# A decoder layer on eight cores: ScalarE's casts of expert weights move behind the third softmax group's exp, and GpSimd's low parts follow

## The chip, the cores and the metric

The kernel runs on one Trainium2 chip, on all 8 cores, one sequence of the batch on each. The cores don't talk to each other; they read the same weights from the chip's memory. The time is the device time in microseconds of the slowest core, as the median of several runs.

## What is computed

One decoder layer of 128 tokens by 256 channels per core: `x` goes through attention, through a recurrent mixing with a context (a decayed running sum over the tokens), and through a mixture of 8 experts (one shared, 7 routed, the top 3 of them weighted). All is float32.

```python
x = x + attention(layernorm(x))        # 16 heads of 128; weights are 4-bit codes times a scale per block of 32 rows
x = x + wkv(time_decay, time_first, layernorm(x), ctx)    # y[t] = (e1*aa + e2*v) / (e1*bb + e2), sums decayed by step
x = x + ffn(layernorm(x))              # silu(x@W1[e]) * (x@Wg[e]) @ W2[e], gated, 8 experts
```

The codes and scales are multiplied on the chip (`w = codes * repeat(scales, 32)`), the softmax is over all 128 tokens, and the gate takes the top 3 of a biased softmax.

## The kernel before

The kernel has one hand-written program for each engine; semaphores tie them together. Each engine runs its instructions strictly in the order of its program, so an instruction that waits holds up everything behind it.

**Attention** runs in four groups of four heads, `g` = 0 to 3. For each group TensorE projects the queries and keys (L709), spreads the scale rows over the partitions (`spread_scales`, L696: a matmul whose PSUM result VectorE multiplies into the next weights, L483), transposes the probabilities of the group before (`probs_T`, L734), applies the output projection of the group before that (`project_out`, L752), and then makes the scores (L726), the attention of the group before (`attend`, L742) and the value projection (`project_v`, L673). VectorE adds the biases (L489 queries, L495 keys), multiplies scales into weights (L483), takes the row maxima (`softmax_max`, L501; in halves at L506 for the last group) and normalises (`softmax_norm`, L511 and L517). ScalarE makes the exponentials in place (`softmax_exp`, L366), copies the values out of PSUM (`copy_v`, L373), and the transposed probabilities (`copy_pT`, L379).

**Parts of weights.** The value projection and the experts' matmuls use weights in two parts whose sum is the float32 weight. ScalarE makes the high part by a cast (`high_part`, L355), GpSimd the low part by a subtraction (`low_part`, L287), and TensorE makes three passes over them. The parts live in a ring of 12 slots `w_s0` to `w_s11` ("h" and "l" for high and low). Slots 0 to 3 hold the value weights of the four groups at first; experts' part `l` (0 to 11, here f0 to f11) goes to slot (4 + l) modulo 12. So f0 is `w_s4h` and `w_s4l`, f7 is `w_s11h`, and f8 to f11 use slots 0 to 3 again. `w_s3h` is the value weights of the last group in attention, and f11 in the expert stage.

**Loads.** SyncE issues all 28 weight loads of 512 KB, in a fixed order: 16 for attention, then f0 to f11. They land in 14 staging buffers, so a load from number 14 on waits until the buffer's earlier weights are used: f8 waits for the output projection of group 1, the last (f11) for GpSimd's low part of the last group's values.

**What sets the order around the change** is a few numbers. `high_parts(a, b)` on ScalarE casts f(a) to f(b-1) in one go, at five places: `high_parts(0, HIGH_G2)` in group 2, `high_parts(HIGH_G2, HIGH_G3)` in group 3 ahead of its exp, `high_parts(HIGH_G3, HIGH_KEYS)` behind the last group's copies, `high_parts(HIGH_KEYS, HIGH_X3)` behind the exponentials of the recurrence, and one each behind the experts' tanh from `HIGH_X3` on. `LOW_V3`, `LOW_X2` and `LOW_Y` cut GpSimd's sequence of low parts in the same manner: `LOW_V3` of them ahead of the last group's value weights, those up to `LOW_X2` behind them and ahead of the second layernorm's `rstd` (L282), those up to `LOW_Y` behind the recurrence's products (L338, L340) and ahead of the third `rstd`, the rest behind it. The tuples `HIGHS` and `LOWS` are built from these numbers and tell TensorE and GpSimd which count of `w_hi` and `w_lo` to wait for.

**The later stages**: layernorm, the recurrence (scans on VectorE at L570 and L575, exponentials on ScalarE at L418 to L423), the gate on VectorE (L609 to L631) and the experts (tanh on ScalarE L438, products on VectorE L639 and L641, matmuls L673). `keep_warm` matmuls (L760) fill TensorE's waits in between.

Of the kernel before, what the change touches and what calls it, by code (L numbers as in the profile page):

```python
# [39 lines left out]


UP_AT, DOWN_AT = (0, 1, 2, 3, 5, 6, 8, 9), (4, 7, 10, 11)
HIGH_G2, HIGH_G3, HIGH_KEYS, HIGH_X3 = 4, 7, 8, 12
LOW_V3, LOW_X2, LOW_Y = 4, 6, 7


HIGHS = (0, 1, 2, *(NG + l for l in range(HIGH_G2)), 3, *(NG + l for l in range(HIGH_G2, NFFN)))
# [20 lines left out]
def need(eng, sem, count):  # L68

    if count > 0:  # L70
        eng.wait_ge(sem, count)
# [15 lines left out]
def decoder_layer(nc, x_in, ctx_in, weights, scales, consts, rows, out):  # L87
    with ExitStack() as stack:
# [111 lines left out]
        def heads(t):  # L200
            return t.rearrange("p (h c) -> p h c", h=GH)
# [33 lines left out]
        def turn(n):  # L235


            if n < NG - 1:
                return slice(0, GH), n, heads(t_ps[:]), heads(t_ps[:])
            i = n - (NG - 1)  # L240
            half = lambda b: b[:, 0:HALF // 2].rearrange("p (h c) -> p h c", h=GH // 2)
            return slice(i * GH // 2, (i + 1) * GH // 2), NG - 1, half(bc_ps[i]), half((q_ps, t_ps)[i])
# [104 lines left out]
        def _(act):  # L347
            def high_part(i):
                if i < NG:
                    scaled(act, i, V)  # L350
                else:
                    loaded(act, FFN + i - NG)
                if i >= RING:
                    act.wait_ge(v_psum, i - RING + 1)
                act.copy(parts_of(i)[0][:], whole(i)[:]).then_inc(w_hi, 1)  # L355

            def high_parts(a, b):
                for l in range(a, b):
                    high_part(NG + l)

            def softmax_exp(g):
                act.wait_ge(n_max, g + 1 + (g == NG - 1))
                need(act, r_inv, g)
                for i in range(GH):
                    at = scores_at(g, i)
                    a = act.activation(at, at, ACT.Exp, bias=nmx[:, i:i + 1], accum_out=rsum[:, i:i + 1])  # L366
                    if i == GH - 1 or g == NG - 1 and i == GH // 2 - 1:
                        a.then_inc(e_done, 1)

            def copy_v(g):  # L370
                act.wait_ge(v_psum, g + 1)
                need(act, o_psum, g - 1)
                act.copy(v_sb[g % 2][:], heads(v_ps[:])).then_inc(v_done, 1)  # L373

            def copy_pT(n):
                some, _, t, _ = turn(n)
                act.wait_ge(t_psum, n + 1)
                need(act, o_psum, min(n, NG - 1))
                act.copy(pT[:, some], t).then_inc(pT_done, 1)  # L379
# [17 lines left out]
            for g in range(NG):  # L397
                if g:
                    high_part(g)
                    copy_pT(g - 1)  # L400
                if g == 2:
                    high_parts(0, HIGH_G2)
                if g == NG - 1:
                    high_parts(HIGH_G2, HIGH_G3)
                softmax_exp(g)
                copy_v(g)
            copy_pT(NG - 1)
            copy_pT(NG)
            high_parts(HIGH_G3, HIGH_KEYS)
# [41 lines left out]
        def _(dve):  # L451
# [67 lines left out]
            def outputs(n):  # L519

                some, g, _, o = turn(n)
                dve.wait_ge(o_psum, n + 1)
                need(dve, wo_psum, g - 1)
                at = C_BV + GH * g
                bias = spread_over(cst[:, at + some.start:at + some.stop], S)
                dve.tensor_tensor(oT[g % 2][:, some], o, bias, add).then_inc(o_done, 1)
# [132 lines left out]
        def _(pe):  # L659
# [77 lines left out]
            def attend(n):  # L737
                some, g, _, o = turn(n)
                pe.wait_ge(pT_done, n + 1)
                pe.wait_ge(v_done, g + 1)  # L740
                for i in range(some.start, some.stop):
                    mm = pe.matmul(o[:, i - some.start], v_sb[g % 2][:, i], pT[:, i], start=True, stop=True)  # L742
                mm.then_inc(o_psum, 1)
# [195 lines left out]
```

## Time and profile before

| what | value |
|---|---|
| median of 3 runs | 98.38 us |
| lowest and highest | 97.47 and 100.15 us |
| the profiled execution's own time | 98.61 us |
| its span on the slowest core (core 2) | 96.5 us |
| spans of all cores | 90.6 to 96.5 us |
| busy on core 2: TensorE, VectorE, GpSimd, ScalarE | 84.4, 57.8, 48.0, 39.0 us |

The span runs from the first to the last instruction of a core; the execution's time is what the runs report. The page has the busy time of each engine, the span in 40 equal slices, the chain of work that ended last, and the costliest groups of instructions. Queries of the trace show single engines in order of time, for any core.

### The profile page before, as it was taken

The numbers are of one execution on the slowest core, as the hardware profiler recorded it, in microseconds if no ns is written. First come the engines' busy times: TensorE is split into PE (matmuls) and PEld (weight loads), VectorE is DVE, ScalarE is ACT, GpSimd is POOL, SyncE is SP. The second block draws the span as 40 slices with busy tenths as digits, with TensorE's granted clock in tenths as the row PEclk, the third lists the DMA queues.
The fourth block names the chain that finished last, engine by engine and source line by source line (L and its number), as shares of the span: only waits on it lengthen the run. The fifth ranks groups of instructions, "written<-read, shape, count | busy, mean of one in ns | idle before, by whom it ended". The sixth has DMA issues, their size and how long they took to land.

```text
span 96.5 us, 1465 instructions; the slowest of 8 cores (90.6 to 96.5 us)
## 1 busy us (share of the span) xinstructions
PE 84.4 (87%) x501; PEld 73.7 (76%) x501; DVE 57.8 (60%) x126; ACT 39.0 (40%) x91; POOL 48.0 (50%) x42
## 2 busy tenths in 40 slices
PE   2999969998899999993059998999999989999990
PEld 2989958897689989893048894986888867888980
DVE  3345298689795878700783077325983599556731
ACT  6200306254253240487446745602982342424320
POOL 4039505461900072099988990002960999991000
PEclk9999999999999999999955599999999999999999
DMA  1969995999999999999600089500000000000001
GB/s 20 243 156 323 266 287 108 230 347 343 359 322 316 348 306 341 372 333 350 245 17 0 3 248 409 212 7 0 0 0 0 0 0 0 0 7 0 0 0 54
DMA packets 5046, 15.85 MB, mean 164 GB/s; under 512 B 688, under 2 KB 1200, under 8 KB 5040
## 3 DMA queue, kind: packets, MB, share of 16 engines
q1 hardware_dynamic: 5040, 15.77, 51.3%
q8 instruction: 4, 0.07, 0.3%
q14 instruction: 2, 0.02, 0.1%
HBM read 15.64 MB, written 0.13 MB: 163 GB/s over the span
## 4 chain that ended last, share of the span: by engine, by line
PE 38%; DMA 27%; DVE 14%; issue 6%; POOL 6%; ACT 4%; SPq 2%; DVEq 0%; ACTq 0%; POOLq 0%
DMA w_st<-weights 27%; PE w_ps L752 6%; PE w_ps L673 6%; PE bc_ps L760 5%; DVE w_st L483 4%; PE q_ps L673 3%; PE bc_ps L673 3%; POOL w_s0l L287 2%; POOL w_s1l L287 2%; PE q_ps L709 2%; ACT s_ps L366 2%; PE bc_ps L696 1%; PE k_ps L673 1%; DVE qT L489 1%; PE t_ps L742 1%
## 5 line engine op out<-in xcount | busy, mean ns | idle before, releaser
L483 DVE TENSOR_TENSOR w_st<-w_st,bc_ps 128x512 f32<-128x512 f32 x26 | 16.6, 682 | 3.7 <-PE bc_ps L696 2.2
L696 PE MATMUL bc_ps<-sc,spread 128*128 128x512 f32 x26 | 10.3, 479 | 5.8 <-DVE w_st L483 5.8
L752 PE MATMUL w_ps<-w_st,oT 128*128 128x256 f32 x32 | 9.6, 443 | 0.0
L696 PEld LDWEIGHTS bc_ps<-sc,spread 128*128 128x128 f32 x26 | 4.4, 209 | 6.6 <-issue 6.6
L282 POOL TENSOR_TENSOR rstd<-veps,mhalf 128x1 f32<-128x1 f32 x3 | 1.7, 560 | 14.7 <-DVE veps L461 14.7
L709 PEld LDWEIGHTS k_ps<-xnf,w_st 128*128 128x128 f32 x64 | 7.7, 191 | 1.4 <-DVE w_st L483 1.2
L709 PE MATMUL k_ps<-xnf,w_st 128*128 128x128 f32 x64 | 7.9, 276 | 1.0 <-DVE w_st L483 1.0
L287 POOL TENSOR_TENSOR w_s2l<-w_st,w_s2h 128x1024 fp32r<-128x1024 f32 x2 | 4.8, 2379 | 7.8 <-ACT w_s2h L355 7.8
L709 PEld LDWEIGHTS q_ps<-xnf,w_st 128*128 128x128 f32 x64 | 7.8, 192 | 0.4
L709 PE MATMUL q_ps<-xnf,w_st 128*128 128x128 f32 x64 | 7.8, 275 | 0.0
L752 PEld LDWEIGHTS w_ps<-w_st,oT 128*128 128x128 f32 x32 | 6.8, 227 | 1.0
L366 ACT ACTIVATE s_ps<-s_ps,nmx 128x128 f32<-128x128 f32 x14 | 4.7, 339 | 7.0 <-DVE nmx L501 5.0
L760 PE MATMUL bc_ps<-sc,spread 128*128 128x512 f32 x29 | 7.2, 400 | 0.0
L287 POOL TENSOR_TENSOR w_s0l<-w_st,w_s0h 128x1024 fp32r<-128x1024 f32 x2 | 4.8, 2394 | 4.4 <-ACT w_s0h L355 4.4
L760 PEld LDWEIGHTS bc_ps<-sc,spread 128*128 128x128 f32 x29 | 5.4, 188 | 1.1
L287 POOL TENSOR_TENSOR w_s1l<-w_st,w_s1h 128x1024 fp32r<-128x1024 f32 x2 | 4.8, 2380 | 2.2 <-ACT w_s1h L355 2.2
L764 PE MATMUL bc_ps<-ident 128*128 128x128 f32 x16 | 3.8, 431 | 1.7 <-POOL ident L297 1.7
L287 POOL TENSOR_TENSOR w_s3l<-w_st,w_s3h 128x1024 fp32r<-128x1024 f32 x2 | 4.8, 2380 | 0.2 <-ACT w_s3h L355 0.2
L764 PEld LDWEIGHTS bc_ps<-ident 128*128 128x128 f32 x16 | 3.5, 331 | 1.7 <-POOL ident L297 1.7
L511 DVE RECIPROCAL rinv<-rsum 128x4 f32<-128x4 f32 (+1 forms) x5 | 0.8, 169 | 6.5 <-ACT s_ps L366 6.5
L726 PEld LDWEIGHTS s_ps<-kT,qT 128*128 128x128 f32 x28 | 4.2, 209 | 0.4
L287 POOL TENSOR_TENSOR w_s4l<-w_st,w_s4h 128x1024 fp32r<-128x1024 f32 x1 | 2.4, 2371 | 4.0 <-ACT w_s4h L355 4.0
(259 smaller groups left out, 205.0 us busy)
## 6 DMA issues: line engine op xcount, KB each, us to landing
w_st<-weights SPq DMA_DIRECT2D x28, 512.0 KB, 15.2
sc_raw<-scales SPq DMA_DIRECT2D x2, 256.0 KB, 6.7
row<-rows SPq DMA_DIRECT2D x1, 135.0 KB, 13.8
x<-x_in SPq DMA_DIRECT2D x1, 128.0 KB, 2.8
ctxT<-ctx_in SPq DMA_DIRECT2D x1, 128.0 KB, 18.4
out<-x SPq DMA_DIRECT2D x1, 128.0 KB, 1.7
cst<-consts SPq DMA_DIRECT2D x1, 33.0 KB, 7.0
```

The source lines that it names most:

```text
L282: pool.tensor_tensor(rstd[:], veps[:], mhalf[:], ALU.pow).then_inc(ln_rs, 1)
L287: pool.tensor_tensor(lo[:], whole(i)[:], hi[:].bitcast(F32), ALU.subtract).then_inc(w_lo, 1)
L366: a = act.activation(at, at, ACT.Exp, bias=nmx[:, i:i + 1], accum_out=rsum[:, i:i + 1])
L483: dve.tensor_tensor(half, half, spread_banks(c)[k][:], mult).then_inc(row_mul, 1)
L489: dve.scalar_tensor_tensor(qT[:], heads(q_ps[:]), SCALE, bias, mult, add).then_inc(q_done, 1)
L673: mm = pe.matmul(out_, l[a], r[b], start=start and n == i == 0, stop=stop and n == len(passes) - 1 and i == len(pairs) - 1)
L696: pe.matmul(spread_banks(c)[k][:], lhs, sc[c // TABLE][:], start=True, stop=True).then_inc(bc_psum, 1)
L709: mm = pe.matmul(ps[:, i * S:(i + 1) * S], w[:, at:at + DH], xnf[:, kt], start=kt == 0, stop=kt == KT - 1)
L726: mm = pe.matmul(scores_at(g, i), qT[:, i], kT[:, i], start=True, stop=True)
L752: mm = pe.matmul(w_ps[:, 0:D], oT[g % 2][:, i], w[:, at[i]:at[i] + D], start=False, stop=g == NG - 1 and i == GH - 1)
L760: pe.matmul(bc_ps[1][:], lhs, sc[0][:], start=True, stop=True)
L764: pe.matmul(bc_ps[1][:, 0:P], ident[:], ident[:], start=True, stop=True)
```

## The change

In group 2 ScalarE's casts of expert weights move from in front of the exp to behind the copy of the values, and there are three of them instead of four. Group 3 casts two ahead of its exp (f3 and f4) instead of three (f4 to f6). Three (f5 to f7) instead of one stand behind the last group's copies. f8 to f10 stand behind the recurrence's exponentials, and f11 moves from there to behind the first tanh. On GpSimd the last group's value weights come after two experts' low parts instead of four, and f5's low part moves behind the recurrence's products.

```diff
 UP_AT, DOWN_AT = (0, 1, 2, 3, 5, 6, 8, 9), (4, 7, 10, 11)
-HIGH_G2, HIGH_G3, HIGH_KEYS, HIGH_X3 = 4, 7, 8, 12
-LOW_V3, LOW_X2, LOW_Y = 4, 6, 7
+HIGH_G2, HIGH_G3, HIGH_KEYS, HIGH_X3 = 3, 5, 8, 11
+LOW_V3, LOW_X2, LOW_Y = 2, 5, 7
...
                 if g:
                     high_part(g)
                     copy_pT(g - 1)
-                if g == 2:
-                    high_parts(0, HIGH_G2)
                 if g == NG - 1:
                     high_parts(HIGH_G2, HIGH_G3)
                 softmax_exp(g)
                 copy_v(g)
+                if g == 2:
+                    high_parts(0, HIGH_G2)
```

On ScalarE, from the cast of group 2's value weights on (`w_s4h` to `w_s7h` are f0 to f3; the first L366 is the exp of group 2, `w_s3h` the value weights of group 3):

```order
 L355 CAST w_s2h<-w_st 128x1024
 L379 COPY pT<-t_ps 128x512
+L366 ACTIVATE s_ps,rsum<-s_ps,nmx 128x128 x4
+L373 COPY v<-v_ps 128x512
 L355 CAST w_s4h<-w_st 128x1024
 L355 CAST w_s5h<-w_st 128x1024
 L355 CAST w_s6h<-w_st 128x1024
-L355 CAST w_s7h<-w_st 128x1024
-L366 ACTIVATE s_ps,rsum<-s_ps,nmx 128x128 x4
-L373 COPY v<-v_ps 128x512
 L355 CAST w_s3h<-w_st 128x1024
 L379 COPY pT<-t_ps 128x512
```

The exp and the copy of the values of group 2 now stand directly behind the copy of group 1's transposed probabilities, and three casts stand between them and group 3's own cast.

Further on, on ScalarE in group 3, the two rows of L366 being its exp in halves (`w_s8h` to `w_s11h` are f4 to f7):

```order
+L355 CAST w_s7h<-w_st 128x1024
 L355 CAST w_s8h<-w_st 128x1024
-L355 CAST w_s9h<-w_st 128x1024
-L355 CAST w_s10h<-w_st 128x1024
 L366 ACTIVATE s_ps,rsum<-s_ps,nmx 128x128 x2
 L366 ACTIVATE k_ps,rsum<-k_ps,nmx 128x128 x2
 L373 COPY v<-v_ps 128x512
 L379 COPY pT<-bc_ps 128x256 x2
+L355 CAST w_s9h<-w_st 128x1024
+L355 CAST w_s10h<-w_st 128x1024
 L355 CAST w_s11h<-w_st 128x1024
```

f3 comes in front of group 3's exp, f5 and f6 go behind the last copies.

On GpSimd, the low parts from f1 to the products of the recurrence (`w_s3l` is the last group's value weights, L282 the second `rstd`):

```order
 L287 TENSOR_TENSOR w_s5l<-w_st,w_s5h 128x1024
+L287 TENSOR_TENSOR w_s3l<-w_st,w_s3h 128x1024
 L287 TENSOR_TENSOR w_s6l<-w_st,w_s6h 128x1024
 L287 TENSOR_TENSOR w_s7l<-w_st,w_s7h 128x1024
-L287 TENSOR_TENSOR w_s3l<-w_st,w_s3h 128x1024
 L287 TENSOR_TENSOR w_s8l<-w_st,w_s8h 128x1024
-L287 TENSOR_TENSOR w_s9l<-w_st,w_s9h 128x1024
 L282 TENSOR_TENSOR rstd<-veps,mhalf 128x1
 L338 TENSOR_TENSOR past_ev<-past_e,ctxT 128x2x128
 L340 TENSOR_TENSOR own_ev<-own_e,ctxT 128x256
+L287 TENSOR_TENSOR w_s9l<-w_st,w_s9h 128x1024
```

The last group's low part is two places earlier, and f5's stands behind the two products. The order of instructions on TensorE, VectorE and SyncE is the same in both kernels.

## Rows read from the trace of the kernel before

**Rows 1.** The cores: span, mean granted TensorE clock.
```profile
core 1: 90.6 us, clock 1.000
core 2: 96.5 us, clock 0.963
...
core 4: 94.9 us, clock 0.964
```

**Rows 2.** The page's 40 slices of core 2: granted clock in tenths, GB/s moved.
```profile
PEclk9999999999999999999955599999999999999999
...
GB/s 20 243 156 323 266 287 108 230 347 343 359 322 316 348 306 341 372 333 350 245 17 0 3 248 409 212 7 0 0 0 0 0 0 0 0 7 0 0 0 54
```

**Rows 3.** The chain that ended last, core 2: start us, us, what.
```profile
26.67 17.35 DMA w_st<-weights
...
44.99 1.51 ACT s_ps L366 x8
...
79.69 0.29 DVE we L631
```

**Rows 4.** ScalarE of core 2 in order of time: start us, us, instruction [idle before].
```profile
39.70 1.05 ACT L355 CAST w_s4h<-w_st 128x1024 fp32r<-128x1024 f32 x1 [4.54 <-DMA w_st<-weights]
...
42.34 1.05 ACT L355 CAST w_s6h<-w_st 128x1024 fp32r<-128x1024 f32 x1 [0.26 <-DMA w_st<-weights]
44.04 1.04 ACT L355 CAST w_s7h<-w_st 128x1024 fp32r<-128x1024 f32 x1 [0.66 <-DMA w_st<-weights]
...
51.93 1.05 ACT L355 CAST w_s8h<-w_st 128x1024 fp32r<-128x1024 f32 x1
...
56.78 0.34 ACT L366 ACTIVATE s_ps<-s_ps,nmx 128x128 f32<-128x128 f32 x1 [1.91 <-DVE nmx L506]
...
67.02 0.63 ACT L418 ACTIVATE past_e<-k_ps,u_past 128x128 f32<-128x128 f32 x2 [4.56 <-PE k_ps L680]
...
77.35 0.47 ACT L438 ACTIVATE th<-k_ps,half_r 128x256 f32<-128x256 f32 x1 [0.28 <-PE k_ps L673]
```

**Rows 5.** VectorE of core 2 in order of time, 37 to 41 us.
```profile
37.80 0.68 DVE L501 TENSOR_REDUCE nmx<-s_ps 128x4 f32<-128x512 f32 x1
...
39.15 1.27 DVE L483 TENSOR_TENSOR w_st<-w_st,bc_ps 128x512 f32<-128x512 f32 x2
```

**Rows 6.** TensorE of core 2 in order of time, 40 to 59 us.
```profile
40.18 1.95 PE L709 MATMUL q_ps<-xnf,w_st 128*128 128x128 f32 x16
...
42.44 1.95 PE L709 MATMUL k_ps<-xnf,w_st 128*128 128x128 f32 x16
49.37 1.19 PE L696 MATMUL bc_ps<-sc,spread 128*128 128x512 f32 x2 [4.99 <-DVE w_st L483]
...
51.20 3.62 PE L752 MATMUL w_ps<-w_st,oT 128*128 128x256 f32 x8
```

**Rows 7.** TensorE of core 1 in order of time, 43 to 49 us.
```profile
43.01 1.95 PE L709 MATMUL k_ps<-xnf,w_st 128*128 128x128 f32 x16
46.25 0.70 PE L696 MATMUL bc_ps<-sc,spread 128*128 128x512 f32 x2 [1.29 <-DVE w_st L483]
...
47.22 1.89 PE L752 MATMUL w_ps<-w_st,oT 128*128 128x256 f32 x8
```

**Rows 8.** ScalarE of core 1: the first instruction of group 3's exp.
```profile
50.84 0.34 ACT L366 ACTIVATE s_ps<-s_ps,nmx 128x128 f32<-128x128 f32 x1
```

**Rows 9.** TensorE of core 4: the K projection of group 3.
```profile
41.68 1.95 PE L709 MATMUL k_ps<-xnf,w_st 128*128 128x128 f32 x16
```

**Rows 10.** GpSimd of core 2 in order of time, 40 to 76 us.
```profile
40.82 2.37 POOL L287 TENSOR_TENSOR w_s4l<-w_st,w_s4h 128x1024 fp32r<-128x1024 f32 x1 [4.05 <-ACT w_s4h L355]
...
65.26 0.58 POOL L282 TENSOR_TENSOR rstd<-veps,mhalf 128x1 f32<-128x1 f32 x1 [7.52 <-DVE veps L461]
...
68.44 0.75 POOL L340 TENSOR_TENSOR own_ev<-own_e,ctxT 128x256 f32<-128x256 f32 x1
...
74.91 0.55 POOL L282 TENSOR_TENSOR rstd<-veps,mhalf 128x1 f32<-128x1 f32 x1 [3.34 <-DVE veps L461]
```

## Prediction, before the change was run

> **What bounds the kernel now.** I read the cores first, then the 40 slices, the chain that ended last, and ScalarE, VectorE, TensorE and GpSimd in order of time around the third attention group (g = 2 in the code; exp(g), scores(g) and so on below).
>
> The time is that of the slowest core, and the cores differ: core 2 needs 96.5 us, core 1 only 90.6 us, with the same instructions [rows 1]. The profiled execution took 98.61 us, so 2.1 us lie around the longest span. TensorE's clock is at its upper level (2.4 GHz) except in slices 21 to 23 of 2.41 us each, some 48 to 55 us, where 0.5 of it was granted, that is 1.2 GHz [rows 2].
>
> The chain explains both. It runs through the weights' transfers until 44.02 us and from there through exp(2) [rows 3]. ScalarE is a queue: behind copy_pT(1) stand four casts of expert weights, w_s4h to w_s7h, and only then exp(2). Each cast waits for its transfer: the first starts at 39.70, the fourth at 44.04 [rows 4]. What exp(2) itself needs, the maxima of L501, is done at 37.80 + 0.68 = 38.48 [rows 5]. So exp(2) stands ready for 44.99 - 38.48 = 6.5 us behind work that nobody needs before the expert stage.
>
> TensorE goes on until the K projection of group 3 is done (42.44 + 1.95 = 44.4). The next step, the spread of a scale at L696, needs banks that VectorE frees only after the softmax of group 2: it starts at 49.37, after 4.99 us idle [rows 6]. From then on it is cold: the eight matmuls of L752 take 3.62 us on core 2, against 1.89 us on core 1 at full clock [rows 6, 7].
>
> **The change part by part.** *exp(2) ahead of the casts.* On core 2 exp(2) starts at 38.5 and takes 1.51 [rows 3], until 40.0. VectorE is then busy with the scale of the next K weights until 39.15 + 1.27 = 40.4 [rows 5]. The normalisation (a small reciprocal and one pass over 128x512, which takes 0.68 in L501's row) is some 0.9 us more, so done at 41.3, before the Q projection ends at 40.18 + 1.95 = 42.1 [rows 6]. From here the queries, the scale of V and the keys of group 3 follow TensorE, not the softmax. The queries (one pass, 0.68) and the two halves of V's scale (1.27, as K's) end near 44.0, so L696 can follow the K projection at 44.35 rather than 49.37: the 4.99 us go.
>
> Core 1 shows the limit of that gain. Its casts waited less, its L696 idled only 1.29 us, and its clock did not fall. From L696 to exp(3) it took 50.84 - 46.25 = 4.59 us [rows 7, 8]; core 2 took 56.78 - 49.37 = 7.41 us for the same steps at half clock [rows 4, 6]. With no idle time left ahead of it, I expect the full clock there: 7.41 - 4.59 = 2.8 us more.
>
> From exp(3) to the end nothing differs between cores: 96.5 - 56.78 = 39.7 us on core 2, 90.6 - 50.84 = 39.8 us on core 1. So what is won at exp(3) is won at the end, unless something new is late behind it.
>
> Sum by core. Core 2: 5.0 + 2.8 = 7.8, span 88.7. Core 1: only its idle 1.3, span 89.3. Core 4, of 94.9 us, starts its K projection at 41.68 [rows 9], 0.8 us before core 2, so it would end near 88. The slowest core is then core 1, because it started late (its K projection begins at 43.01, the latest of these three). 89.3 + 2.1 = 91.4 us against the execution's own 98.61. The median of the runs shown, 98.38, is 0.2 lower; so 91.2.
>
> *What now stands behind the casts.* Casts f0 to f2 follow copy_v(2), which ends near 40.8 (the Q projection begins at 40.18, behind the value product that it copies; the copy of 128x512 I put at 0.6, an estimate from L501's pass of 0.68). f0 runs to 41.8, f1 to 42.8, f2, landed by 42.34, to 43.8. Then w_s3h, whose scale ends at 44.0, to 45.0, and copy_pT(2), whose transposes end near 45.5 (the spread and the transposes took from 46.25 to 47.22 on core 1, and the last matmul's end lies a little behind that). So the casts are hidden on this core, with 0.5 us to spare at copy_pT(2). Behind copy_pT(2), casts f3 (landed by 44.04) and f4 end by 48.1. exp(3) is wanted at 44.35 + 4.59 = 48.9. f4's landing is not seen, since its cast started without a wait at 51.93. Landings lie 1.3 to 1.7 us apart by the starts of the casts, so I estimate 45.3 to 45.7. Bounds: if f4 came two such steps later still (49.1), its cast would end at 50.1 and cost 1.2 us; a gain beyond the sum is excluded, since exp(3) cannot start ahead of its scores. I take nothing, the case nearest to the rows.
>
> *GpSimd.* Its first expert low part starts at 41.8, not 40.82. Six low parts of 2.37 (w_s4l, w_s5l, w_s3l, w_s6l, w_s7l, w_s8l) end at 56.0; the second rstd is wanted at 65.26 - 7.8 = 57.5 [rows 10]. w_s3l, now third, ends at 48.9; its matmuls are the last pass of the value product, which stands behind the scores (exp(3) at 48.9), attend(2) and a spread. After own_ev (69.2 - 7.8 = 61.4) stand two low parts instead of one, until 66.1; the third rstd is wanted at 74.91 - 7.8 = 67.1. The two rstd are covered with 1.5 and 1.0 us to spare, w_s3l with what attend(2), the spread and two passes take, beside TensorE's and VectorE's work; uncovered, each microsecond of delay costs one.
>
> *The cast moved behind tanh(0)*, w_s3h for the last down weights, delays tanh(1) from 77.35 to about 78.1 in the old time scale [rows 4]. Its result is used after the gate's weights, ready only at 79.69 + 0.29 = 79.98 [rows 3]. Nothing. Casts f5 and f6, now between copy_pT and the decay copy, fill ScalarE's idle 4.56 us there (the keys' exp starts at 67.02) [rows 4]: nothing.
>
> *SP's queue.* Its instructions keep their order. The wait for the last weights' buffer is two counts lower, and the low part that it stands for is third, not fifth. Weights f8 wait for the output projection of group 1, which now ends some 7.8 us earlier on core 2, so transfers f8 to f11 move forward with it.
>
> *What speaks against the moved transfers.* While all cores load, core 2 gets 306 to 372 GB/s in slices 9 to 19; in slice 25, where its f8 to f11 run and quicker cores have finished theirs, 409 [rows 2]. So transfers of one core slow another's. The moved f8 to f11 of a quick core can fall beside f4 to f7 of a late one: by these rates a transfer of 512 KB takes 1.54 us at 340 rather than 1.28 at 409, so f4 lands up to 0.3 us later, inside the 0.8 us before exp(3). The sum stays, and the second rival below gets 0.10 rather than 0.05.
>
> The Trainium skill (HBM Reference, Specifications (TRN2)) puts the same as a rule: the two cores of a pair share one memory domain, some 358 GB/s each when both stream and some 425 alone. The trace's 306 to 372 and 409 agree; by the rule too, only the neighbour's transfers get longer, and the sum would be the same 91.2.
>
> **The rivals.** *A: as above, 91.2 us.* Spread: if no core starts late as core 1 did, core 2 decides (88.7 + 2.1 = 90.8), and if its loads are early too, a core like core 4 (about 90). The runs of before lay up to 1.8 us above their median (100.15); loads 1.5 us later all along would give some 92.7.
>
> *B: the wait comes back smaller.* f2 lands after 43.5 or f4 after 47.9 on the slowest core, and copy_pT(2) or exp(3) waits for a transfer again. For it: the new order still mixes casts that wait for transfers into the attention's queue. Against it: 0.5 us of slack at copy_pT(2), 0.8 at exp(3) and two transfers' time for f4, and TensorE otherwise undisturbed. At 2 us too late: 91.2 + 2 = 93.2.
>
> *C: GpSimd is late at an rstd or at w_s3l.* Slack at the rstd is 1 to 1.5 us, and a low part took 2.37 [rows 10]. At 20% longer, six of them lose 2.8, which is 1.3 more than their slack: 92.5.
>
> *D: slower than before.* The same place as B: cast f2 ahead of w_s3h and copy_pT(2). When f2 lands d later than 43.5, attend(2) and all behind it move by d, and where TensorE then goes cold as core 2's did after its 4.99 us, another 2.8 is lost. Break-even is 7.8 = d + 2.8, d = 5: f2 at 48.5 or later; at 50.5, 98.6 + 2 = 100.6. Against it: f2 had landed at 42.34 on the slowest core, 6 us before that.
>
> *E: the change has no effect on exp(2).* The order shows exp(2) directly behind copy_pT(1), and no weight load is among its waits. I give it nothing; its time would be 98.4.
>
> **How the numbers follow.** A 0.80, B 0.10, C 0.06, D 0.02; 0.02 is left for a hold-up that I do not see and that eats nearly all (97). A measurement tells about 2% of 98.4 from no change, so faster is below 96.4. A, B and C lie there, 0.96, less 0.01 for a large B: 0.95. Same 0.03, slower 0.02. The range, 89.9 to 93.4, holds A's spread and B at 2 us.
>
> **What would show it.** In the profile after: exp(2) within 0.1 us of L501's end; L696 behind group 3's K projection with no idle time; L752 at about 1.9 us and a clock of 1.0 from 45 to 55 us on every core; exp(3) some 6.4 us after the K projection's start; 39.7 us from there to the end; all cores within 3 us. Wrong would be: ScalarE idle on a transfer ahead of w_s3h, copy_pT(2) or exp(3); an rstd that starts directly behind a low part; a slice of clock 0.5 behind 45 us; more than 39.9 us from exp(3) to the end.

## The result, and the profile after

| | kernel before | changed kernel |
|---|---|---|
| median | 98.45 us (4 runs, 97.47 to 100.15) | 91.1 us (4 runs, 90.98 to 91.36) |
| profiled execution, span of the slowest core | 98.61, 96.5 us | 91.07, 89.0 us |
| spans of all cores | 90.6 to 96.5 us | 87.4 to 89.0 us |

The ratio is 0.9288, with a 95% interval of 0.9216 to 0.936: faster, and 0.1 us from the forecast of 91.2. In many executions of the experiments below two or more cores of a die showed a lower granted clock (0.83 to 0.92 in place of 0.96 to 1.00) and the time was some 3 to 9 us longer; medians and ratios leave these out, and every other execution over 1.5% above its kernel's fastest, so some kernels have one to three times only.

First the cores of the changed kernel's traced execution, as [rows 1]:

```profile
core 0: 87.4 us, clock 1.000
...
core 2: 89.0 us, clock 1.000
```

The cores now lie within 1.6 us, not 6, and all have the full clock. The page of core 2, granted clock and GB/s in 40 slices, and the shares of the chain that ended last, as [rows 2, 3]:

```profile
PEclk9999999999999999999999999999999999999999
...
GB/s 23 227 154 283 299 325 356 320 315 360 325 346 346 343 330 296 317 291 298 309 225 22 122 291 387 151 0 0 0 0 0 0 0 0 0 7 0 0 0 59
...
PE 74%; DVE 14%; DMA 4%; issue 3%; ACT 1%; POOL 1%; DVEq 0%; ACTq 0%
```

The chain no longer runs through the weights' transfers (4%, and that is the scales at the start): it stays on TensorE. The second hump of GB/s, f8 to f11, stands in slices 23 to 26 of 2.2 us; before it stood in slices 24 to 27 of 2.4, so it began some 6.5 us earlier. The sum of core 2 has 7.8, but its K projection also began 0.47 us later in this execution (42.91 against 42.44).

ScalarE of core 2 in order of time (start us, us, instruction, idle before), as [rows 4]:

```profile
38.99 0.34 ACT L366 ACTIVATE s_ps<-s_ps,nmx 128x128 f32<-128x128 f32 x1 [3.37 <-DVE nmx L501]
...
41.34 1.05 ACT L355 CAST w_s4h<-w_st 128x1024 fp32r<-128x1024 f32 x1
...
45.85 0.58 ACT L379 COPY pT<-t_ps 128x512 f32<-128x512 f32 x1 [0.23 <-PE t_ps L734]
...
49.26 0.34 ACT L366 ACTIVATE s_ps<-s_ps,nmx 128x128 f32<-128x128 f32 x1 [0.93 <-DVE nmx L506]
...
49.87 0.20 ACT L366 ACTIVATION_READ_ACCUMULATOR s_ps<-s_ps,nmx 128x1 f32 x1
```

Of the waits shown, ScalarE's are now for VectorE and TensorE; the casts wait for no weight on this core. VectorE of core 2, as [rows 5], with the steps behind exp(3) too:

```profile
38.27 0.68 DVE L501 TENSOR_REDUCE nmx<-s_ps 128x4 f32<-128x512 f32 x1
...
49.97 1.28 DVE L483 TENSOR_TENSOR w_st<-w_st,bc_ps 128x512 f32<-128x512 f32 x2
51.16 0.16 DVE L511 RECIPROCAL rinv<-rsum 128x2 f32<-128x2 f32 x1
```

exp(2) starts at 38.99, behind maxima that end at 38.27 + 0.68 = 38.95. TensorE of core 2, as [rows 6, 7], with the start-up matmuls of L770 (`WARM_X1` of them, each shown as two):

```profile
7.06 4.02 PE L770 MATMUL w_ps<-ident 128*128 128x128 f32 x20
...
42.91 1.95 PE L709 MATMUL k_ps<-xnf,w_st 128*128 128x128 f32 x16
44.68 0.70 PE L696 MATMUL bc_ps<-sc,spread 128*128 128x512 f32 x2
...
45.65 1.89 PE L752 MATMUL w_ps<-w_st,oT 128*128 128x256 f32 x8
...
48.27 1.06 PE L742 MATMUL t_ps<-pT,v 128*128 128x128 f32 x8
...
50.56 0.62 PE L673 MATMUL v_ps<-w_s3l,xnTh 128*128 128x512 f32 x2
```

L696 has no idle time before it (4.99 us in [rows 6]), and L752 takes 1.89 us, as on core 1 before [rows 7]. GpSimd of core 2, as [rows 10]:

```profile
47.16 2.36 POOL L287 TENSOR_TENSOR w_s3l<-w_st,w_s3h 128x1024 fp32r<-128x1024 f32 x1
...
57.74 0.57 POOL L282 TENSOR_TENSOR rstd<-veps,mhalf 128x1 f32<-128x1 f32 x1 [1.23 <-DVE veps L461]
...
67.39 0.55 POOL L282 TENSOR_TENSOR rstd<-veps,mhalf 128x1 f32<-128x1 f32 x1 [1.04 <-DVE veps L461]
```

Both `rstd` still wait for VectorE, with 1.23 and 1.04 us to spare; w_s3l ends at 49.52 and its pass begins at 50.56.

One measure serves for all experiments, since it leaves out when a core started: from the start of group 3's K projection to exp(3), and from there to the end. On core 2 that is 49.26 - 42.91 = 6.35 and 89.0 - 49.26 = 39.74. On all eight cores the first is 6.34 or 6.35 (before 7.8 to 14.5), the second 39.7 to 39.8 (before 39.6 to 39.8). I call their sum, 46.1, the **stretch**.

### The profile page after: what moved, and what is told of

Read it like the earlier page. It is cut to its first block, busy times and chain, and to the rows that moved or that the text cites. A ratio compares the mean times of both kernels' runs of the same rounds, so it can differ in the third digit from the quotient of the medians.

```text
span 89.0 us, 1465 instructions; the slowest of 8 cores (87.4 to 89.0 us)
## 1 busy us (share of the span) xinstructions
PE 82.2 (92%) x501; PEld 72.6 (82%) x501; DVE 57.5 (65%) x126; ACT 38.7 (43%) x91; POOL 48.0 (54%) x42
## 4 chain that ended last, share of the span: by engine, by line
PE 74%; DVE 14%; DMA 4%; issue 3%; ACT 1%; POOL 1%; DVEq 0%; ACTq 0%
PE q_ps L709 8%; PE bc_ps L696 7%; PE w_ps L752 7%; PE w_ps L673 6%; PE k_ps L709 6%; PE bc_ps L760 5%; PE v_ps L673 5%; PE w_ps L770 4%; DMA sc_raw<-scales 4%; DVE w_st L483 4%; PE t_ps L742 4%; PE s_ps L726 4%; PE q_ps L673 3%; PE bc_ps L673 3%; PE k_ps L673 2%
## 5 line engine op out<-in xcount | busy, mean ns | idle before, releaser
L483 DVE TENSOR_TENSOR w_st<-w_st,bc_ps 128x512 f32<-128x512 f32 x26 | 16.6, 680 | 2.9 <-PE bc_ps L696 1.8
L696 PE MATMUL bc_ps<-sc,spread 128*128 128x512 f32 x26 | 9.8, 458 | 1.5 <-DVE w_st L483 0.9
L366 ACT ACTIVATE s_ps<-s_ps,nmx 128x128 f32<-128x128 f32 x14 | 4.7, 339 | 9.5 <-DVE nmx L501 8.5
L752 PE MATMUL w_ps<-w_st,oT 128*128 128x256 f32 x32 | 7.9, 379 | 0.0
L760 PE MATMUL bc_ps<-sc,spread 128*128 128x512 f32 x29 | 7.2, 400 | 0.0
L760 PEld LDWEIGHTS bc_ps<-sc,spread 128*128 128x128 f32 x29 | 5.4, 188 | 1.1
L752 PEld LDWEIGHTS w_ps<-w_st,oT 128*128 128x128 f32 x32 | 5.7, 190 | 0.6
L696 PEld LDWEIGHTS bc_ps<-sc,spread 128*128 128x128 f32 x26 | 4.2, 200 | 2.2 <-issue 2.1
L764 PE MATMUL bc_ps<-ident 128*128 128x128 f32 x16 | 3.8, 431 | 1.7 <-POOL ident L297 1.7
L282 POOL TENSOR_TENSOR rstd<-veps,mhalf 128x1 f32<-128x1 f32 x3 | 1.7, 558 | 6.8 <-DVE veps L461 6.8
L764 PEld LDWEIGHTS bc_ps<-ident 128*128 128x128 f32 x16 | 3.5, 330 | 1.7 <-POOL ident L297 1.7
L770 PEld LDWEIGHTS w_ps<-ident 128*128 128x128 f32 x20 | 4.2, 310 | 0.2
L770 PE MATMUL w_ps<-ident 128*128 128x128 f32 x20 | 4.0, 390 | 0.0
```

Source lines behind the costliest of these rows:

```text
L483: dve.tensor_tensor(half, half, spread_banks(c)[k][:], mult).then_inc(row_mul, 1)
L696: pe.matmul(spread_banks(c)[k][:], lhs, sc[c // TABLE][:], start=True, stop=True).then_inc(bc_psum, 1)
L752: mm = pe.matmul(w_ps[:, 0:D], oT[g % 2][:, i], w[:, at[i]:at[i] + D], start=False, stop=g == NG - 1 and i == GH - 1)
L760: pe.matmul(bc_ps[1][:], lhs, sc[0][:], start=True, stop=True)
L764: pe.matmul(bc_ps[1][:, 0:P], ident[:], ident[:], start=True, stop=True)
L770: pe.matmul(w_ps[:, 0:P], ident[:], ident[:], start=True, stop=True)
```

## The experiments

Kernels 1 to 4 ran on one chip, 5 to 8 on a second, 9 to 11 on a third, 12 on a fourth. The kernel before took 96.0 us on the first (one run), 95.92 and 97.09 on the second, 97.53 and 97.81 on the third, 97.11 to 97.42 on the fourth.

**1. The place alone.** The casts stand behind the copy of the values; all seven numbers are those of before (five of them differ from the changed kernel's).

```diff
-HIGH_G2, HIGH_G3, HIGH_KEYS, HIGH_X3 = 3, 5, 8, 11
-LOW_V3, LOW_X2, LOW_Y = 2, 5, 7
+HIGH_G2, HIGH_G3, HIGH_KEYS, HIGH_X3 = 4, 7, 8, 12
+LOW_V3, LOW_X2, LOW_Y = 4, 6, 7
```

> The exp of group 2 stands ahead of the casts, all six numbers are those of the kernel before. Theory (the place gives the gain, and GpSimd's order has to follow it): exp(2) starts with its maxima as in the changed kernel, but the last group's low part is fifth on GpSimd again and ends some 4 x 2.35 + 2.36 = 11.8 us after 42.5, at 54.2 on a core like core 2, where the third pass of the value product stands ready at 50.6. So 3.6 us of the 7.4 are given back: 91.1 + 3.6 = 94.7 us, up to 1.5 more where TensorE's clock falls in that wait. Rival (the place alone decides, GpSimd's order is a detail): 91 to 91.5 us.

95.99 us, against 96.0 of the kernel before on that chip, one time each. exp(2) starts 0.03 to 0.04 us behind its maxima on every core, as in the changed kernel, but the wait comes back at the end of group 3. GpSimd, ScalarE and TensorE of core 2 of this kernel (ended at 93.4 us):

```profile
50.25 2.33 POOL L287 TENSOR_TENSOR w_s3l<-w_st,w_s3h 128x1024 fp32r<-128x1024 f32 x1
```

```profile
47.83 0.35 ACT L366 ACTIVATE s_ps<-s_ps,nmx 128x128 f32<-128x128 f32 x1
```

```profile
52.63 1.22 PE L673 MATMUL v_ps<-w_s3l,xnTh 128*128 128x512 f32 x2 [3.48 <-POOL w_s3l L287]
53.65 1.05 PE L752 MATMUL w_ps<-w_st,oT 128*128 128x256 f32 x2
```

w_s3l, fifth in GpSimd's row, is ready at 52.58, and its pass stands 52.63 - 47.83 = 4.80 us behind exp(3) instead of 50.56 - 49.26 = 1.30. TensorE then goes cold: two matmuls of L752 take 1.05 us, and the granted clock is 0.96 to 0.98 on seven cores. From exp(3) to the end it is 93.4 - 47.83 = 45.6 us, 5.8 more; on core 7, the one that stayed at full clock, 42.9, 3.2 more. So with the old numbers the moved casts bring nothing: what they save at exp(2) is lost at w_s3l. Of the five numbers the wait points to GpSimd's `LOW_V3`; experiments 4 to 8 change each of the five alone.

**2. The numbers alone.** The casts stay ahead of exp(2), with the changed kernel's numbers.

```diff
+                if g == 2:
+                    high_parts(0, HIGH_G2)
                 if g == NG - 1:
                     high_parts(HIGH_G2, HIGH_G3)
                 softmax_exp(g)
                 copy_v(g)
-                if g == 2:
-                    high_parts(0, HIGH_G2)
```

> The six numbers are those of the changed kernel, but the three casts of group 2 still stand ahead of its exp. Theory (place): exp(2) still waits for a transfer, that of f2 in place of f3, which starts 1.7 us sooner on core 2 before (42.34 against 44.04), so 98.4 - 1.7 = 96.7 us, down to 94 if the shorter wait leaves TensorE's clock up on the slowest core. Rival (the numbers carry the gain): 91 to 92 us.

95.23, 94.56 and 95.32 us, and 96.07 in the traced execution. There exp(2) still stands behind casts that wait for weights on most cores, up to 5.04 us behind its maxima; ScalarE and TensorE of core 6 of this kernel:

```profile
41.03 1.05 ACT L355 CAST w_s6h<-w_st 128x1024 fp32r<-128x1024 f32 x1 [0.49 <-DMA w_st<-weights]
41.98 0.33 ACT L366 ACTIVATE s_ps<-s_ps,nmx 128x128 f32<-128x128 f32 x1
```

```profile
46.35 1.19 PE L696 MATMUL bc_ps<-sc,spread 128*128 128x512 f32 x2 [3.28 <-DVE w_st L483]
...
48.19 3.62 PE L752 MATMUL w_ps<-w_st,oT 128*128 128x256 f32 x8
```

The idle time is 3.28 us (4.88 on this core in the trace of before; how much of that is the cast left out in front, and how much earlier landings, these runs don't separate), and the cold clock stays on three cores (0.96 to 0.98). On this chip, against the one time of 96.0, the place alone brings nothing, the numbers alone 0.8 us at the median, which is less than the 2% that the measurement tells from no change, and both, even with one low part misplaced as in experiment 4, 3.6 us (96.0 to 92.4).

**3. The kernel before, its wait kept warm.** Matmuls into a bank that is free then run while L696 waits, and show what the cold clock cost.

```diff
+                if g == NG - 1:
+                    pe.wait_ge(o_done, 2)
+                    for _ in range(16):
+                        pe.matmul(t_ps[:], spread[:, 0:P // BLK, :].rearrange("p a b -> p (a b)"), sc[0][:],
+                                  start=True, stop=True)
```

> The kernel before, with 16 matmuls of 512 columns behind the K projection of group 3 into a bank that is free there; their results are not used. They take about 16 x 0.213 = 3.4 us, less than the 4.99 us that TensorE waits there on the slowest cores. Theory (2.8 us of core 2's loss is the lower clock that the wait brings about): L752 stays at 1.9 us and the slowest cores end 2.8 us earlier, at some 95.6 us; the quick cores, which waited 1.3 to 3 us, lose up to 2 us and stay below them. Rival (the slow matmuls have another cause, such as the casts beside them): 98.4 us, L752 still at 3.4 to 3.6 us.

TensorE and ScalarE of core 1 of this kernel (L786 are the added matmuls):

```profile
43.95 3.88 PE L786 MATMUL t_ps<-sc,spread 128*128 128x512 f32 x16
49.64 0.70 PE L696 MATMUL bc_ps<-sc,spread 128*128 128x512 f32 x2 [1.80 <-DVE w_st L483]
...
50.61 1.89 PE L752 MATMUL w_ps<-w_st,oT 128*128 128x256 f32 x8
```

```profile
54.22 0.34 ACT L366 ACTIVATE s_ps<-s_ps,nmx 128x128 f32<-128x128 f32 x1
```

L752 takes 1.89 us on every core. On this core exp(2) stood 6.97 us behind its maxima, and yet from L696 to exp(3) it took 54.22 - 49.64 = 4.58 us, where core 2 of the kernel before took 7.41: 2.8 us for the clock, as forecast. Core 0 of the kernel before, with the same 6.97 us, took 55.90 - 48.81 = 7.09, so there it was 2.5:

```profile
48.81 1.19 PE L696 MATMUL bc_ps<-sc,spread 128*128 128x512 f32 x2 [5.45 <-DVE w_st L483]
```

```profile
55.90 0.34 ACT L366 ACTIVATE s_ps<-s_ps,nmx 128x128 f32<-128x128 f32 x1 [1.58 <-DVE nmx L506]
```

The time, 96.03 us, is not below the 96.0 of before on that chip, and one time each doesn't show the gain. The slowest core is core 1 with its long wait (93.9 us); in the execution of 96.0 no core took more than 93.8, so its waits may have been shorter (it was not traced). Cores with a short wait also lose, since they wait for the added matmuls (9.93 us from K to exp(3) on four of them). Two more executions took 97.61 and 97.77 us, with a granted clock of 0.98 on one and on three cores; whether the added matmuls bridged every wait there was not traced.

**4. One more expert's low part ahead of w_s3l.**

```diff
-LOW_V3, LOW_X2, LOW_Y = 2, 5, 7
+LOW_V3, LOW_X2, LOW_Y = 3, 5, 7
```

> The changed kernel with three experts' low parts ahead of the last group's on GpSimd in place of two. Theory: that low part ends 2.35 us later, at 51.85 on core 2, and the third pass of the value product, ready at 50.56, waits 1.3 us: 92.4 us on every core. Rival (the pass has cover behind it, so nothing is lost): 91.1 us.

92.53, 91.88 and 92.43 us. TensorE of core 2:

```profile
49.39 0.73 PE L673 MATMUL v_ps<-w_s3l,xnTh 128*128 128x512 f32 x2 [1.20 <-POOL w_s3l L287]
```

The pass comes 2.6 us behind exp(3) instead of 1.3 on all cores, and exp(3) to the end takes 40.7 to 40.8 us, 1.05 more: a low part of 2.37 less the 1.04 us of cover, less 0.3 that is caught up later.

**5. One more low part ahead of the second rstd.**

```diff
-LOW_V3, LOW_X2, LOW_Y = 2, 5, 7
+LOW_V3, LOW_X2, LOW_Y = 2, 6, 7
```

> The changed kernel with f5's low part back ahead of the second rstd on GpSimd. Theory: seven low parts in a row end at 56.5 + 2.35 = 58.85 on core 2, where that rstd is released at 57.7, so it is 1.1 us late and the end with it: 92.2 us. Rival (the wait is hidden behind VectorE's copy of x): 91.1 us.

91.97 to 92.78 us in four runs; ratio to before 0.9564 (0.9392 to 0.9736). GpSimd of core 2:

```profile
55.50 2.38 POOL L287 TENSOR_TENSOR w_s9l<-w_st,w_s9h 128x1024 fp32r<-128x1024 f32 x1
57.85 0.56 POOL L282 TENSOR_TENSOR rstd<-veps,mhalf 128x1 f32<-128x1 f32 x1
```

The `rstd` follows its low part with no idle time, and exp(3) to the end is 1.1 us longer (1.1 to 1.3 on all cores): 2.37 less the 1.23 of cover.

**6. Five casts, not three, ahead of w_s3h and copy_pT(2).**

```diff
-HIGH_G2, HIGH_G3, HIGH_KEYS, HIGH_X3 = 3, 5, 8, 11
+HIGH_G2, HIGH_G3, HIGH_KEYS, HIGH_X3 = 5, 5, 8, 11
```

> The changed kernel with five casts (f0 to f4) between the values' copy of group 2 and the cast of group 3's value weights; none ahead of exp(3) then. Theory (a late transfer in that place holds copy_pT(2) and costs what it is late beyond the slack): on a core whose f4 lands at 47.1, as core 4's did, copy_pT(2) ends at 49.7 in place of 45.4 and attend(2), wanted at 47.2, waits 2.5 us: about 92.5 us; on a core whose f4 lands by 45, 0 to 0.9 us. So 91.8 to 92.8. Rival (the order behind exp(2) does not matter): 91.1 us.

91.08 to 92.11 us in four runs, median 91.9; ratio 0.9506 (0.9365 to 0.9647). ScalarE, TensorE and VectorE of core 2, the slowest:

```profile
43.68 1.05 ACT L355 CAST w_s6h<-w_st 128x1024 fp32r<-128x1024 f32 x1 [2.05 <-DMA w_st<-weights]
...
46.46 1.04 ACT L355 CAST w_s8h<-w_st 128x1024 fp32r<-128x1024 f32 x1 [0.46 <-DMA w_st<-weights]
...
48.36 0.58 ACT L379 COPY pT<-t_ps 128x512 f32<-128x512 f32 x1
```

```profile
48.98 1.16 PE L742 MATMUL t_ps<-pT,v 128*128 128x128 f32 x8 [2.27 <-ACT pT L379]
```

```profile
50.18 0.69 DVE L526 TENSOR_TENSOR oT<-t_ps,cst 128x512 f32<-128x512 f32 x1 [2.67 <-PE t_ps L742]
...
51.98 0.16 DVE L511 RECIPROCAL rinv<-rsum 128x2 f32<-128x2 f32 x1
```

This is the place of rivals B and D. The casts of f2 to f4 wait for their transfers (2.05, 0.23 and 0.46 us), copy_pT(2) ends at 48.94, and TensorE idles 2.27 us ahead of attend(2), which starts 7.78 us behind the K projection instead of 5.36. The stretch is 48.7 instead of 46.1 us, and nearly all of the 2.6 is attend(2)'s 2.4: VectorE waits for it at L526, and its reciprocal starts at 51.98. exp(3) is 1.28 us late as well, but its first half ends at 49.65, so the reciprocal does not wait for it. w_s3l, ready at 50.90, is ahead of its pass at 51.38. On cores 4 and 6, where no cast from f1 on shows a wait, the stretch is the changed kernel's 46.1.

copy_pT(2) ends 4.2 us later here than in the changed kernel, seen from the K projection (7.74 against 3.52 us), and attend(2) starts only 2.4 later. The rest is cover: in the changed kernel copy_pT(2) ends at 45.85 + 0.58 = 46.43 and attend(2) starts at 48.27, 1.84 us on. Core 0 of this kernel agrees: copy_pT(2) ends 2.8 us later, and the stretch is 1.05 longer.

**7. Four casts, not two, ahead of exp(3).**

```diff
-HIGH_G2, HIGH_G3, HIGH_KEYS, HIGH_X3 = 3, 5, 8, 11
+HIGH_G2, HIGH_G3, HIGH_KEYS, HIGH_X3 = 3, 7, 8, 11
```

> The changed kernel with four casts (f3 to f6) ahead of exp(3) in place of two. Theory (exp(3) pays for every cast and transfer beyond its 0.9 us of slack): the four end at 46.33 + 4 x 0.95 = 50.1 on core 2, 0.9 us late, and on a core whose f6 lands at 49.7 some 2.5 us late: 92.0 to 92.7 us. Rival (exp(3) has hidden cover): 91.1 us.

89.8 and 90.16 us, not slower; ratio 0.9324 (0.9068 to 0.958). A third execution took 91.24 us, with two cores of 89.0 and 89.1 us at full clock; it was not traced. My theory fell. exp(3) does come later on every core, 7.2 instead of 6.35 us behind the K projection, but from there to the end it takes 38.8 to 39.1 us: all but up to 0.3 comes back. ScalarE and VectorE of core 5 of this kernel (ended at 87.5 us; the accumulator reads belong to the exp):

```profile
48.63 0.33 ACT L366 ACTIVATE s_ps<-s_ps,nmx 128x128 f32<-128x128 f32 x1
...
49.24 0.20 ACT L366 ACTIVATION_READ_ACCUMULATOR s_ps<-s_ps,nmx 128x1 f32 x1
```

```profile
48.47 1.28 DVE L483 TENSOR_TENSOR w_st<-w_st,bc_ps 128x512 f32<-128x512 f32 x2
49.66 0.16 DVE L511 RECIPROCAL rinv<-rsum 128x2 f32<-128x2 f32 x1
```

VectorE comes to the reciprocal at 49.66 in any case, behind the outputs (L526) and the scale (L483); the exp's first half, which the reciprocal needs, is done at 49.44. The cover behind exp(3) was there all along: in the changed kernel above rinv starts at 51.16, and the same half ends at 50.07. That is 1.1 us, and two casts more used 0.86 of it.

**8. The moved cast back ahead of the first tanh.**

```diff
-HIGH_G2, HIGH_G3, HIGH_KEYS, HIGH_X3 = 3, 5, 8, 11
+HIGH_G2, HIGH_G3, HIGH_KEYS, HIGH_X3 = 3, 5, 8, 12
```

> The changed kernel with f11's cast back ahead of the third layernorm's copies on ScalarE, as before the change. Both theories that I weigh put it at nothing: ScalarE idles 2.3 us there, and behind the first tanh the cast delays the second tanh to 70.40, whose result VectorE wants only at 72.5. 91.1 us. If it were 0.5 us or more quicker, the cast behind the first tanh would cost something that I don't see.

90.36 to 90.89 us in three runs; ratio 0.9385 (0.9233 to 0.9536). The stretch is 46.1 us on all cores, as without this edit: the cast costs and brings nothing at either place.

**9 to 11. The start.** In the traced executions of the changed kernel and of its repetition the slowest core is one that ran the start-up matmuls of L770 in 4.0 us; most others need 2.4. Five of them instead of ten, or two more matmuls ahead of them at L764, should help such cores alone; the third kernel is the changed one again.

```diff
-WARM_START, WARM_X1, WARM_X2, WARM_KEYS = 8, 10, 9, 20
+WARM_START, WARM_X1, WARM_X2, WARM_KEYS = 8, 5, 9, 20
```

> The changed kernel with 5 warming matmuls in place of 10 ahead of the first transposes (L770). In the changed kernel the slowest core of each execution is one where those ten run at half clock, 3.8 to 4.4 us in place of 2.4, and everything behind them comes up to 1.9 us late. Theory (their number is what makes those cores late): five fewer give such a core 1 to 1.9 us, and the slowest core ends at about 87.8: 90.0 us. Rival (they bring the clock up, and without them the following matmuls stay slow for longer): 91.1 us or more.

```diff
-WARM_START, WARM_X1, WARM_X2, WARM_KEYS = 8, 10, 9, 20
+WARM_START, WARM_X1, WARM_X2, WARM_KEYS = 10, 10, 9, 20
```

> The changed kernel with 10 warming matmuls in place of 8 at the very start (L764). They fill the 0.3 to 0.8 us in which TensorE waits for the first scales. Theory (that wait is what keeps the clock down on the late cores): no core takes over 2.8 us for L770, slowest span about 88.0: 90.2 us. Rival (two more matmuls of 0.47 us only delay the first spread): 91.1 to 91.6 us, with L770 still near 4 us on some core.

> The changed kernel itself, as the measure for the other two on this chip: 91.1 us, between 90.0 where no core starts late and 91.4.

Five matmuls: 89.82 to 90.75, median 90.3 (four runs; ratio 0.9245, 0.9155 to 0.9334). Two more at L764: 90.3 and 89.79. The changed kernel again: 91.08, 91.13 and 90.42 (ratio 0.9304, 0.9202 to 0.9406). TensorE of core 7 of that repetition, its slowest core at 89.0 us, and of core 3 of it, at 87.4:

```profile
7.14 4.00 PE L770 MATMUL w_ps<-ident 128*128 128x128 f32 x20
```

```profile
6.60 2.39 PE L770 MATMUL w_ps<-ident 128*128 128x128 f32 x20
```

L770 is not the only cause of a late core: core 5 of the changed kernel needed 88.7 us with an L770 of 2.39, and its first K projection waited 0.97 us for scaled weights; on core 3 of the kernel with five matmuls that wait was 1.86, and it was the slowest with 88.4.

The traces of both edits show no L770 of 4 us (1.84 and 2.83 at most), and both medians lie 0.8 to 1 us below the repetition's. That is less than the 2% that the measurement tells from no change: a hint, not a finding.

**12. Five casts ahead of exp(3)**, to see where the cover of experiment 7 ends.

```diff
-HIGH_G2, HIGH_G3, HIGH_KEYS, HIGH_X3 = 3, 5, 8, 11
+HIGH_G2, HIGH_G3, HIGH_KEYS, HIGH_X3 = 3, 8, 8, 11
```

> The changed kernel with HIGH_G3 = 8: five high parts (f3 to f7) instead of three stand ahead of the third group's exp. Theory (in the changed kernel VectorE is still in the second group's outputs and the scale of the high output rows when exp(3)'s first half ends, 1.1 us ahead of rinv; four casts used 0.86 us of that and cost nothing from the start of the third group's K projection to the end): each further cast puts exp(3) about 0.95 us later, so here about 1.8 us behind the changed kernel's, and what exceeds 1.1 us comes out at the end: K start to end 46.6 to 47.0 us instead of 46.07 on most cores, time 90.5 to 91.8 us. Rival 1 (exp(3) is not what the end follows at all, the cover is larger): 46.07 as before, the time of the run with four casts, about 90.0. Rival 2 (no cover, each cast counts from the first): K start to end 47.9, time 92.5 to 93. If f7's transfer holds its cast, exp(3) is later still and K start to end above 47 on those cores alone.

90.83 and 92.07 us; ratio 0.9402 (0.9121 to 0.9684). The traced execution took 94.63 us, through core 4 alone (92.4 us; the others 87.7 to 90.0). First ScalarE and VectorE of core 2 (ended at 88.0 us):

```profile
49.31 0.34 ACT L366 ACTIVATE s_ps<-s_ps,nmx 128x128 f32<-128x128 f32 x1
...
49.92 0.20 ACT L366 ACTIVATION_READ_ACCUMULATOR s_ps<-s_ps,nmx 128x1 f32 x1
```

```profile
50.15 0.17 DVE L511 RECIPROCAL rinv<-rsum 128x2 f32<-128x2 f32 x1 [0.66 <-ACT s_ps L366]
```

exp(3) is 1.81 us later than in the changed kernel (8.16 behind the K projection), the reciprocal now waits 0.66 us for it, and the stretch is 46.85 (K projection at 41.15): 0.75 more, that is 1.81 less the 1.1 of cover. On cores 0, 5, 6 and 7 the stretch is 46.75 to 46.9 as well. Cores 1 and 3, where casts waited some 0.2 us each for their weights, took 47.7 and 47.2 with exp(3) 2.68 and 2.11 us later: again all but 1.1. The theory of 7 holds with its size; the larger cover and the price from the first microsecond are out.

On core 4 the casts of f1 and f2 and those of f6 and f7 waited for their transfers, and exp(3) began 51.25 - 41.09 = 10.16 us behind the K projection, 3.81 later than in the changed kernel. VectorE and TensorE there, and TensorE's granted clock (the number behind the busy times of the five engines) from 52 to 54 us:

```profile
52.09 0.17 DVE L511 RECIPROCAL rinv<-rsum 128x2 f32<-128x2 f32 x1 [2.66 <-ACT s_ps L366]
```

```profile
52.77 0.69 PE L734 MATMUL bc_ps<-ident,probs 128*128 128x128 f32 x2 [2.98 <-DVE probs L517]
```

```profile
52.00:54.00 2.00, 1.23 (x4) 0.82 (x4) 1.18 (x4) 1.60 (x7) 2.00 (x2) 0.50 0.26 96
```

TensorE idled 2.98 us, its granted clock read 0.50 from 52 to 58 us, and the stretch is 51.3 us, 5.2 more: 3.81 less 1.1 is 2.7 for exp(3), and the 2.5 left are the clock's (from this L734 to the first L760 TensorE took 7.15 us, in the changed kernel 4.60). So casts that wait ahead of exp(3) can bring back what the change removed at exp(2), the cold clock with it.

## Why the prediction was right, and where a step missed

- *exp(2) and the wait at L696.* As forecast: 0.03 to 0.04 us behind its maxima on every core, and no idle time at L696.
- *The clock.* As forecast in place and sign: L752 at 1.89 us and a granted clock of 1.000. The size, 2.8 us, holds for core 2: from L696 to exp(3) it took 7.41 us before, and takes 49.26 - 44.68 = 4.58 now. On core 0 the same step gives 2.5 (experiment 3).
- *Stretch and sum.* 6.4 + 39.7 = 46.1 us were forecast and 46.1 measured. The slowest core's K projection began at 42.91, its span is 89.0 (forecast 89.3), and 91.07 - 89.0 = 2.1 us lie around it, as before. The idle terms were each some 0.2 us short: L696 now starts 1.77 us behind the K projection's start, a little ahead of that projection's end at 1.95, so core 1's term, counted from 46.25 - 43.01 = 3.24, comes to 1.5 rather than 1.3.
- *Which core is slowest.* Core 1 was named, and it was core 2; in the other three executions of the changed kernel it was core 1, 7 and 5. A late start goes from core to core with the execution. The sum holds because some core started late in each, and that the latest start of the traced one lies within 0.1 us of core 1's before is luck. The range's lower part, which asked for an execution without one, is what experiments 9 and 10 hint at.
- *What missed: "what is won at exp(3) is won at the end", and the 0.8 us of slack there.* The step read equal times from exp(3) to the end as a chain through exp(3). In those rows exp(3) was on time for VectorE everywhere, so they could not show what a late one costs. Experiments 7 and 12 do: nothing for 1.1 us, then each microsecond one (up to 2.7 us late), and on core 4 of experiment 12, 3.81 us late, 2.5 more for the clock. The slack on core 2 is 0.93 us of idle time ahead of exp(3) and 1.1 behind it, 2.0 in all. The forecast did not hang on it, but rival B's price at exp(3) was too high by the 1.1 of cover.
- *The same miss at copy_pT(2).* The prediction gave 0.5 us of slack there and let attend(2) move with each microsecond beyond it. The idle time ahead of copy_pT(2) is 0.23 us on core 2, and behind it lie 1.84 of cover (experiment 6), so rivals B and D start later than they were put.
- *f4's landing.* Estimated at 45.3 to 45.7 us. On core 4 its cast waited, in ScalarE's row of that core:

```profile
47.13 1.05 ACT L355 CAST w_s8h<-w_st 128x1024 fp32r<-128x1024 f32 x1 [0.80 <-DMA w_st<-weights]
48.21 0.34 ACT L366 ACTIVATE s_ps<-s_ps,nmx 128x128 f32<-128x128 f32 x1
```

  That is 1.4 us above the estimate. The cast ends at 48.18 and exp(3) starts at 48.21, 48.21 - 41.86 = 6.35 us behind that core's K projection. So f4 was still in time, but by luck and not with the 0.8 us of the forecast; behind exp(3) lay the 1.1 us that the forecast did not count.
- *GpSimd.* Slack at the two `rstd` was forecast as 1.5 and 1.0 us, and is 1.23 and 1.04. Experiments 4 and 5 show that a further low part ahead of w_s3l or ahead of the second `rstd` comes through at its length less the cover (and less 0.3 us caught up behind w_s3l), so rival C was one low part away. The third `rstd` was not tried.
- *Rivals B and D.* The wait at copy_pT(2) is real, as experiment 6 shows, and so is the cold clock behind a late exp(3), as core 4 of experiment 12 shows; in its traced executions the changed kernel stays clear of both with three casts at the one place and two at the other. Rival E fell with exp(2)'s start.
- *What the change needs.* The prediction treated GpSimd's new order as something that must not be late. Experiments 1 and 2 show it as a condition of the gain: with the old order of low parts the wait saved at exp(2) turns up at the last pass of w_s3l, and with the new order alone much of the wait at exp(2) stays (up to 5.04 us).

## What to carry to other kernels

When work is moved behind a critical step on an in-order engine, follow each product to the next engine that consumes it: here the moved casts gained nothing (one time each) until GpSimd made w_s3l earlier. A stretch that is equally long on all cores doesn't show that its first instruction is on the path; look at who picks its result up, and whether that engine was still busy. With cores that start at different times, measure from an event of each core's own, and compare the time of the slowest only afterwards.

## What had not been expected of the hardware

The start-up matmuls of L770 ran at two speeds, by core and execution: 2.39 us and 4.02 us for the same 20. In the windows of the changed kernel's core 2, where TensorE had idled 0.60 us ahead of the two matmuls in front of them, the granted clock still reads 1.00:

```profile
7.00:9.00 2.00, 2.00 (x11) 1.94 (x10) 1.02 (x3) 0.00 (x0) 1.51 (x1) 1.00 0.97 278
```

The 20 of L770 take 4.02 / 20 = 201 ns each there, against 2.39 / 20 = 120 ns on the quick cores. The 16 matmuls of L764 ahead of them took 3.78 us on this core and 3.72 on the quick core 3 of experiment 11, 236 and 232 ns each, also with windows at 1.00. The Trainium skill (TensorE: Matmul & The Clock Gate, What's actually happening) says that "the default state is throttled, and activity releases the throttle", and that the number of slow matmuls at a kernel's start varies from run to run. The durations fit that; the granted clock of these windows doesn't, and no run here settles which of them tells the state.
